# Second attention layer: the stacked transposes take turns with the scores in two PSUM rings, and the query-major ring has four banks

## The chip, the cores and the metric

The kernel runs on one core of a Trainium2 chip. The metric is the device time of one execution in microseconds (us), as the median of three runs. The core has a matrix engine (PE, TensorE; its weight loads are listed as PEld), a vector engine (DVE), an activation engine (ACT), a general one (POOL) and a queue engine for transfers (SP). Matrix products land in PSUM, which has eight banks of 512 float32 columns; DVE and ACT carry them from there to SBUF.

## What is computed

Two layers over x of shape 2 x 1024 x 512. In each, a layer norm feeds an attention and a gate, and x + attention * silu(gate) goes on. The first layer has 32 heads of size 128 and a band mask; the second, which the change touches, has 32 query heads of size 16 over 8 key groups and a causal mask:

```python
q = (x @ Wq).reshape(b, t, N_HEADS, HEAD_DIM).transpose(0, 2, 1, 3)      # 32 heads of 16
k = (x @ Wk).reshape(b, t, N_KV, HEAD_DIM).transpose(0, 2, 1, 3)         # 8 groups
q = _apply_rope(q, cos, sin); k = _apply_rope(k, cos, sin)
k_h = jnp.repeat(k, GROUP_SIZE, axis=1); v_h = jnp.repeat(v, GROUP_SIZE, axis=1)
scores = jnp.einsum('bhqd,bhkd->bhqk', q, k_h) / math.sqrt(HEAD_DIM)
scores = jnp.where(causal[None, None], jnp.finfo(scores.dtype).min, scores)
attn = jax.nn.softmax(scores, axis=-1)
ctx = jnp.einsum('bhqk,bhkd->bhqd', attn, v_h)
return ctx.transpose(0, 2, 1, 3).reshape(b, t, D_OUT) @ Wo
```

## The kernel before

The program handles the two batches one after the other: first layer, second layer, output. Engines run hand-written instruction lists and meet at semaphores; nothing reorders them, so each list's order is the order in the code.

In the second layer every score is computed twice. The **query-major** pass has queries on the partitions: DVE takes each row's maximum (`maximum`, L1522 for a full block of 512 keys, L1519 for the block that holds the diagonal), and `max_rows` (L1530 to L1534) writes the negated maxima into the stacked query tile `q_st`. The **key-major** pass has keys on the partitions and adds that maximum inside the product, so that ACT can apply the exponential right out of PSUM (`exp1`, L1171) and the result `p1` is already the stationary side's partner for the product with the values (`pv1`, L921).

Both passes read operands that have been transposed. POOL stacks high and low parts of q and k in `k_st` and `q_st`; PE transposes four 128 x 128 blocks into one bank (`stack_T`, L887), and one engine copies the bank to SBUF: ACT (L1164) for the keys ("K", into kT1), for the queries with the maximum ("T2", into qTb) and for the early "T1"; DVE (L1510) for the other "T1", the queries without the maximum (into qTa). A stack comes in two halves of 512 columns.

PSUM in this stage, by bank: KM = 0 to 2 is a ring for key-major scores, QM = 3 to 5 a ring for query-major scores, X1 = 6 is the one bank of all stacks, Y1 = 7 collects the value product. A score may be written when the score three places earlier in its own ring has been consumed (semaphore `km_exp` or `qm_max`); a stack when the stack before it has been copied (`x_evac`).

The stage runs thus. A **prologue** computes the 72 query-major scores of the first three head pairs, with fourteen stack halves in between and, at its end, the first eight key-major scores. Then come eight **groups** g = 0 to 7 of twelve **steps** c = 0 to 11. PE's list of a step is: four times one key-major score `k` of the chunk two steps ahead and one query-major score `q` of a later head pair, alternating (k0 q0 k1 q1 k2 q2 k3 q3; k and q use different halves of the array's rows); then at most one stack half, by the table X_STEP (T2 at c = 0, 1, 7, 8; K at c = 2, 3; T1 at c = 4, 5, 9, 10); then `pv1` of this step's chunk. ACT's list of a step is four exponentials, then the copy of a K or T2 half, and after c = 3 and c = 11 the copy of the value product (L1177). DVE's list is four maxima, `max_rows` where a pair ends (c = 5, 11), the copy of a T1 half, and at c = 3 and c = 4 of groups 2, 4 and 6 a `divide_half` (a reciprocal over 512 columns, L1541, and a product, L1543). Chunks are 512, 384, 256, 128, 512, 512, 512, 512, 512, 384, 256 and 128 columns wide for c = 0 to 11. No query-major scores are left for the second half of group 6 and for group 7.

Of the kernel before, what the change touches and what calls it, by code (L numbers as in the profile page):

```python
# [14 lines left out]
P = 128  # L15
# [25 lines left out]
def build(nc, a, out):  # L41

    ctx = ExitStack()
    with ctx:
# [112 lines left out]
        with phd:  # L157
# [27 lines left out]
            nm1 = sbuf(phd, "nm1", [P, 2, 2, 2, NT])  # L185
            junk = sbuf(phd, "junk", [P, 3, 512], BF)
            o_st = sbuf(phd, "o_st", [P, 2, 512])
# [18 lines left out]

            "wo1_loaded", "kst_ready", "qst_ready", "x_psum", "x_evac", "qm_psum", "qm_max", "nm_ready",
            "km_psum", "km_exp", "p_masked", "v1_ones", "pv1_psum", "pv1_evac", "o_moved0", "o_moved1", "ctx_ready", "y_psum", "y_ready", "y_stored0", "y_stored1",
# [5 lines left out]
            "sync": ("y_stored0", "y_stored1", "o_moved0", "o_moved1",),  # L214
            "vector": ("y_ready", "xT_lo_done", "qm_max", "ctx_ready", "qkv_evac", "ffn_lin", "g0_lin",),
            "scalar": ("x_evac", "km_exp", "pv1_evac",),
            "gpsimd": (),
# [119 lines left out]
        NE = GQ * CH  # L337
        KM, QM, X1, Y1 = 0, 3, 6, 7

# [14 lines left out]

        def x_list():

            pre = [(what, g, p, half) for what, g, p in X_PRE for half in range(2)]
            return pre + [(what, g + dg, p, half) for g in range(NQ1) for what, dg, p, half in X_STEP.values() if g + dg < NQ1]

        X_ORDER = {x: n for n, x in enumerate(x_list())}  # L360
        XB = len(X_ORDER)

        def x_turn(g, c):
# [9 lines left out]
        def qm_entry(e):  # L373

            return (1 - e % 2,) + q_chunks()[e // 2]

        block = ctx.enter_context(nc.Block())
# [109 lines left out]
        def _(pool):  # L487
# [26 lines left out]
            for b in range(B):  # L514
# [98 lines left out]
                def mask_diagonal(g, c):  # L613

                    pool.wait_ge(s["km_exp"], ONE + NE * NQ1 * b + NE * g + GQ * (c + 1))
# [17 lines left out]
                whole = slice(0, NT)  # L633
                pool.wait_ge(s["x_psum"], XB * b + X_ORDER["T2", 0, 1, 1] + 1)
                k_stack(2, whole, True)
                q_stack_hi(2, whole)
                q_stack_lo(2, whole, True)
                for g in range(NQ1):
                    for c in DIAG:
                        mask_diagonal(g, c)  # L640
                        if g + 3 < NQ1 and c == 9:
                            pool.wait_ge(s["x_psum"], XB * b + X_ORDER["T2", g + 1, 1, 1] + 1)
# [8 lines left out]
        def _(pe):  # L651
# [27 lines left out]
            for b in range(B):  # L679
# [190 lines left out]

                E0, V0, P0 = NE * NQ1 * b, NT * b, 2 * NQ1 * b

                def stack_T(x):

                    what, g, p, half = x
                    n = X_ORDER[x]
                    pe.wait_ge(s["x_evac"], ONE + XB * b + n)
                    if what == "K":
# [5 lines left out]
                    for i in range(4):  # L884
                        t = 4 * half + i
                        src = k_st[:, g % 2, t, :, :] if what == "K" else q_st[:, g % 2, t, 2 * p:2 * p + 2, :]
                        last = pe.matmul(psum[:, X1, i * P:(i + 1) * P].bitcast(R), src.rearrange("p a n -> p (a n)"),  # L887
                                         ident_r[:], start=True, stop=True, is_transpose=True)
                    last.then_inc(s["x_psum"], 1)

                def q_scores(g, p, e):

                    n = 2 * CH * (2 * g + p) + e
# [3 lines left out]
                    pe.matmul(psum[:, QM + n % 3, 0:w], qTa[rows, p, i * P:(i + 1) * P], kT1[rows, g % 3, k0:k0 + w],  # L897
                              start=True, stop=True).then_inc(s["qm_psum"], 1)

                def k_scores(g, c, j):  # L900

                    n = NE * g + GQ * c + j
# [3 lines left out]
                    pe.matmul(psum[:, KM + n % 3, 0:w], kT1[rows, g % 3, i * P:(i + 1) * P],  # L906
                              qTb[rows, 2 * (g % 2) + j // 2, q0:q0 + w], start=True, stop=True).then_inc(s["km_psum"], 1)

                def pv1(g, c):
# [5 lines left out]
                    else:  # L915
                        pe.wait_ge(s["km_exp"], ONE + E0 + NE * g + GQ * (c + 1))
                    if i == 0:
# [11 lines left out]
                for what, g, p in (("K", 0, 0), ("T1", 0, 0), ("T1", 0, 1), ("K", 1, 0)):  # L929
                    for half in range(2):  # L930
                        stack_T((what, g, p, half))
                    if what == "T1":
                        if p == 0:
                            pe.wait_ge(s["x_evac"], ONE + XB * b + X_ORDER["T1", 0, 0, 1] + 1)
                        for e in range(12 * p, 12 * p + 12):
                            q_scores(0, 0, e)
                for e in range(2 * CH):
                    q_scores(0, 1, e)
                    if e in (6, 10):
                        stack_T(("T1", 1, 0, (e - 6) // 4))  # L940
                    if e in (16, 20):
                        stack_T(("T2", 0, 0, (e - 16) // 4))
                for e in range(2 * CH):
                    q_scores(1, 0, e)
                    if e in (6, 10):
                        stack_T(("T2", 0, 1, (e - 6) // 4))
                    if e == 12:
                        pe.wait_ge(s["x_evac"], ONE + XB * b + X_ORDER["T2", 0, 1, 1] + 1)
                    if e >= 16:
                        k_scores(0, (e - 16) // GQ, (e - 16) % GQ)  # L950

                for g in range(NQ1):
                    for c in range(CH):
                        nxt = (g, c + 2) if c + 2 < CH else (g + 1, c + 2 - CH)
                        if c + 2 == CH and g + 1 < NQ1:
                            pe.wait_ge(s["x_evac"], ONE + XB * b + X_ORDER["T2", g + 1, 1, 1] + 1)
                        if c == CH // 2 and g + 2 < NQ1:
                            pe.wait_ge(s["x_evac"], ONE + XB * b + X_ORDER["T1", g + 2, 0, 1] + 1)
                        if c == 0 and 0 < g < NQ1 - 1:
                            pe.wait_ge(s["x_evac"], ONE + XB * b + X_ORDER["T1", g + 1, 1, 1] + 1)  # L960
                        q = qm_turn(g, c)
# [23 lines left out]
        def _(act):  # L985
# [12 lines left out]
            for b in range(B):  # L998
# [156 lines left out]
                act.wait_ge(s["ffn_done"], NT * (b + 1))  # L1155
                E0, P0 = NE * NQ1 * b, 2 * NQ1 * b

                def stack_evac(x):
# [3 lines left out]
                    dst = {"K": kT1[:, g % 3, cols], "T1": qTa[:, p, cols], "T2": qTb[:, 2 * (g % 2) + p, cols]}[what]  # L1162
                    act.wait_ge(s["x_psum"], XB * b + X_ORDER[x] + 1)
                    act.activation(dst, psum[:, X1, :], ACT.Copy).then_inc(s["x_evac"], 1)  # L1164

                def exp1(g, c, j):

                    n = NE * g + GQ * c + j
                    act.wait_ge(s["km_psum"], E0 + n + 1)
                    w = k_chunks()[c][2]  # L1170
                    act.activation(p1[:, c % 3, j, 0:w], psum[:, KM + n % 3, 0:w], ACT.Exp).then_inc(s["km_exp"], 1)  # L1171

# [12 lines left out]
                for g in range(NQ1):  # L1185
                    for c in range(CH):
                        nxt = (g, c + 2) if c + 2 < CH else (g + 1, c + 2 - CH)
                        for j in range(GQ):
# [10 lines left out]
        def _(dve):  # L1199
# [50 lines left out]
            for b in range(B):  # L1250
# [252 lines left out]

                E0 = NE * NQ1 * b

                def stack_evac(x):

                    what, g, p, half = x
                    dve.wait_ge(s["x_psum"], XB * b + X_ORDER[x] + 1)
                    dve.tensor_copy(qTa[:, p, 512 * half:512 * half + 512], psum[:, X1, :]).then_inc(s["x_evac"], 1)  # L1510

                def maximum(g, p, e):

                    n = 2 * CH * (2 * g + p) + e
                    h, i, k0, w = qm_entry(e)
                    dve.wait_ge(s["qm_psum"], E0 + n + 1)
                    src, dst = psum[:, QM + n % 3, 0:w], nm1[:, p, h, k0 // 512, i:i + 1]
                    if k0 + w == (i + 1) * P:
                        last = dve.tensor_tensor_reduce(junk[:, n % 3, 0:w], src, mask_q[:, 512 - w:512], 1.0, -3.0e38,  # L1519
                                                        ALU.add, ALU.max, dst)  # L1520
# [126 lines left out]
```

## Time and profile before

| what | value |
|---|---|
| median of 3 runs | 3824.14 us (3821.58 to 3833.95) |
| the profiled execution, its own time | 3818.77 us |
| its span (first to last instruction) | 3816.7 us |
| PE / PEld / DVE / ACT / POOL busy | 93 / 74 / 69 / 49 / 34 % of the span |
| mean granted clock of PE | 0.932 |
| score stage of the second layer, batch 0 | 1532.6 to 1901.8 us |
| the same, batch 1 | 3422.9 to 3783.6 us |

The profile is of one execution. In its rows the idle time before an instruction stands in brackets with what ended it. A granted clock of 1.00 means 2.4 GHz, 0.50 means 1.2 GHz; a number between is a stretch with some of each. In the table by windows each engine's busy time stands with its number of instructions, then the mean granted clock and the transfers' share.

### The profile page before, as it was taken

To read this page: it belongs to the slowest core of one execution; us is meant where nothing else is said; L and a number is where in the kernel's file an instruction comes from. 1 tells how busy PE (TensorE), PEld (TensorE's weight loads), DVE (VectorE), ACT (ScalarE), POOL (GpSimd) and SP (SyncE) were. 2 spreads that over 40 slices of the span, in tenths; PEclk is the share of its full clock that TensorE was granted. 3 is DMA by queue.
4 is the path that set the end of the run, shared out by engine and by line. 5 is a ranking of instruction groups with operands and counts; after the bars stand their busy time and mean duration, and the time that the engine had idled before them with its cause. 6 is when DMAs were issued, how large, how long until landed. Compare 5 with 4: busy or idle time off the path is not lost.

```text
span 3816.7 us, 57957 instructions
## 1 busy us (share of the span) xinstructions
PE 3554.9 (93%) x21648; PEld 2814.3 (74%) x21648; DVE 2638.3 (69%) x4921; ACT 1865.8 (49%) x3820; POOL 1285.6 (34%) x1321
## 2 busy tenths in 40 slices
PE   6899999999999997888889999999999999978889
PEld 5688888888888886444367888888888888864443
DVE  5677767767776776777366776777677677767882
ACT  1455555555555551366414555555455555414663
POOL 2534343433434303222125343444334343041210
PEclk8999999999999998688679999999999999987996
DMA  4211110111111010000022110111101010100000
GB/s 148 69 29 37 29 39 20 40 34 29 39 26 42 23 45 31 15 15 15 14 86 70 26 40 23 44 30 31 37 23 45 23 40 22 49 36 9 13 17 31
DMA packets 75575, 136.59 MB, mean 36 GB/s; under 512 B 12962, under 2 KB 13732, under 8 KB 74788
## 3 DMA queue, kind: packets, MB, share of 16 engines
q1 hardware_dynamic: 72932, 127.65, 11.9%
q10 hardware_dynamic: 2368, 5.24, 0.4%
q8 instruction: 176, 2.88, 0.3%
q14 instruction: 99, 0.81, 0.1%
HBM read 73.08 MB, written 9.44 MB: 22 GB/s over the span
## 4 chain that ended last, share of the span: by engine, by line
PE 84%; DVE 9%; issue 3%; ACT 3%; DMA 1%; POOL 0%; DVEq 0%; SPq 0%; ACTq 0%; POOLq 0%
PE psum L228 20%; PE psum L230 19%; PE psum L229 19%; PE psum L782 10%; PE psum L921 4%; PE psum L906 3%; DVE junk L1519 2%; PE psum L897 2%; PE psum L887 2%; DVE nm L1522 2%; PE psum L979 2%; ACT p L1171 1%; PE psum L771 1%; DVE sumT L1541 1%; DVE probs L1383 1%
## 5 line engine op out<-in xcount | busy, mean ns | idle before, releaser
L1392 DVE TENSOR_TENSOR pT_lo<-psum,pT_hi 128x512 fp32r<-128x512 f32 (+1 forms) x1024 | 590.5, 618 | 475.5 <-ACT pT_hi L1098 475.5
L1089 ACT ACTIVATE probs<-psum,stat 128x896 f32<-128x896 f32 x512 | 518.7, 1013 | 333.4 <-DVE stat L1375 331.5
L1098 ACT ACTIVATE pT_hi<-psum 128x512 fp32r<-128x512 f32 (+1 forms) x1024 | 501.0, 544 | 317.0 <-PE psum L782 307.3
L1375 DVE TENSOR_REDUCE stat<-psum 128x1 f32<-128x896 f32 x512 | 553.2, 1081 | 2.7 <-PE psum L230 2.5
L228 PE MATMUL psum<-pT_hi,v_lo 128*128 128x256 f32 x1792 | 500.7, 279 | 3.9 <-issue 3.7
L1383 DVE TENSOR_SCALAR probs<-probs,stat 128x896 f32<-128x896 f32 x512 | 491.0, 959 | 18.2
L230 PE MATMUL psum<-pT_hi,v_hi 128*128 128x256 f32 x1792 | 501.1, 280 | 0.0
L229 PE MATMUL psum<-pT_lo,v_hi 128*128 128x256 f32 x1792 | 498.8, 278 | 0.0
L782 PE MATMUL psum<-ident,probs 128*128 128x128 f32 x3584 | 475.9, 273 | 0.3
L228 PE MATMUL psum<-kT_hi,qT_lo 128*128 128x512 f32 (+1 forms) x1024 | 459.8, 449 | 6.9 <-ACT probs L1089 6.9
L545 POOL TENSOR_TENSOR qT_lo<-q_f,qT_hi 128x512 fp32r<-128x512 f32 x128 | 172.1, 1345 | 845.9 <-ACT qT_hi L1033 845.9
L1171 ACT ACTIVATE p<-psum 128x512 f32<-128x512 f32 (+3 forms) x768 | 324.4, 500 | 218.0 <-PE psum L906 214.9
L782 PEld LDWEIGHTS psum<-ident,probs 128*128 128x128 f32 x3584 | 408.6, 140 | 19.9 <-issue 0.6
L230 PE MATMUL psum<-kT_hi,qT_hi 128*128 128x512 f32 (+1 forms) x1024 | 376.0, 367 | 0.0
L229 PE MATMUL psum<-kT_lo,qT_hi 128*128 128x512 f32 (+1 forms) x1024 | 371.7, 363 | 0.0
L228 PEld LDWEIGHTS psum<-pT_hi,v_lo 128*128 128x128 f32 x1792 | 337.6, 188 | 13.0 <-issue 8.0
L906 PEld LDWEIGHTS psum<-qTb,kT 64*128 64x128 f32 x768 | 141.8, 222 | 272.5 <-ACT p L1171 135.9
L229 PEld LDWEIGHTS psum<-pT_lo,v_hi 128*128 128x128 f32 x1792 | 336.4, 188 | 5.0
L230 PEld LDWEIGHTS psum<-pT_hi,v_hi 128*128 128x128 f32 x1792 | 338.2, 189 | 0.0
L906 PE MATMUL psum<-qTb,kT 64*128 64x512 f32 (+3 forms) x768 | 278.4, 463 | 41.5 <-ACT p L1171 36.8
L897 PE MATMUL psum<-kT,qTa 64*128 64x512 f32 (+3 forms) x768 | 274.4, 472 | 41.4 <-DVE nm L1519 24.5
L535 POOL TENSOR_TENSOR q_f<-raw,cosT 128x512 f32<-128x512 f32 x128 | 204.5, 1597 | 179.9 <-ACT raw L1027 170.4
(234 smaller groups left out, 7231.1 us busy)
## 6 DMA issues: line engine op xcount, KB each, us to landing
swp<-raw SPq DMA_DIRECT2D x320, 128.0 KB, 2.3
w_st<-in_wq SPq DMA_DIRECT2D x64, 256.0 KB, 2.6
w_st<-in_wo SPq DMA_DIRECT2D x64, 256.0 KB, 2.6
pr_x<-in_x SPq DMA_DIRECT2D x1, 4096.0 KB, 14.0
xn<-in_x ACTq DMA_DIRECT2D x2, 2048.0 KB, 9.5
w_st<-in_wk SPq DMA_DIRECT2D x16, 256.0 KB, 2.6
w_st<-in_wv SPq DMA_DIRECT2D x16, 256.0 KB, 2.6
g_scratch<-xn SPq DMA_DIRECT2D x2, 2048.0 KB, 8.6
```

What stands on the lines that cost most here:

```text
L228: pe.matmul(dst, ll, rh, start=start, stop=False)
L229: pe.matmul(dst, lh, rl, start=False, stop=False)
L230: return pe.matmul(dst, lh, rh, start=False, stop=stop)
L782: last = pe.matmul(psum[:, TA + i // 4, (i % 4) * P:(i % 4 + 1) * P], probs[:, t % 3, i * P:(i + 1) * P], ident[:], start=True, stop=True, ...
L897: pe.matmul(psum[:, QM + n % 3, 0:w], qTa[rows, p, i * P:(i + 1) * P], kT1[rows, g % 3, k0:k0 + w], start=True, stop=True).then_inc(s["qm_ ...
L906: pe.matmul(psum[:, KM + n % 3, 0:w], kT1[rows, g % 3, i * P:(i + 1) * P], qTb[rows, 2 * (g % 2) + j // 2, q0:q0 + w], start=True, stop=Tr ...
L1089: act.activation(probs[:, t % 3, :], psum[:, 2 * (t % 2):2 * (t % 2) + 2, :] .rearrange("p a n -> p (a n)")[:, 0:KEYS], ACT.Exp, bias=stat ...
L1098: act.activation(pT_hi[:, (t // 2) % 2, 4 * k:4 * k + n, (t % 2) * P:(t % 2 + 1) * P], psum[:, TA + k, 0:n * P].rearrange("p (k n) -> p k ...
L1171: act.activation(p1[:, c % 3, j, 0:w], psum[:, KM + n % 3, 0:w], ACT.Exp).then_inc(s["km_exp"], 1)
L1375: dve.tensor_reduce(stat[:, 0, t % 4:t % 4 + 1], psum[:, 2 * (t % 2):2 * (t % 2) + 2, :] .rearrange("p a n -> p (a n)")[:, 0:KEYS], AX.X, ...
L1383: dve.tensor_scalar(probs[:, t % 3, :], probs[:, t % 3, :], stat[:, 2, t % 4:t % 4 + 1], None, ALU.mult)\
L1392: dve.tensor_tensor(pT_lo[dst], psum[:, TA + k, 0:n * P].rearrange("p (k n) -> p k n", k=n), pT_hi[dst].bitcast(F), ALU.subtract).then_inc ...
```

## The change

Bank X1 and its semaphores `x_psum` and `x_evac` are gone. QM has four banks, 3 to 6 (NQM = 4); KM keeps three (NKM = 3). `ring_orders` lists what passes through each ring, in PE's order: K, T2 and the prologue's T1 go through the key-major ring, and are counted with the exponentials in `km_psum` and `km_exp`; the T1 halves of the loop go through the query-major ring, counted with the maxima in `qm_psum` and `qm_max`. An entry n may be written when entry n - 3 (key-major) or n - 4 (query-major) of its ring has been consumed. Waits that asked for a finished stack copy now ask for its place in its ring (`stacked`). `junk`, the maxima's scratch tile, has four slots.

No instruction is added, removed or moved on any engine; banks and waits change. On PE, in group 1 of batch 0 at c = 1, these rows stand before (k is L906, q is L897, a T2 half L887, the value product L921):

```order
L906 MATMUL psum<-qTb,kT 128x128 [waits km_exp]
L897 MATMUL psum<-kT,qTa 128x384 [waits qm_max]
L887 MATMUL psum<-ident_r,q_st 128x128 [waits nm_ready,x_evac]
L887 MATMUL psum<-ident_r,q_st 128x128 x3
L921 MATMUL psum<-p,v_st 32x384 [waits p_masked]
```

and these after it:

```order
L930 MATMUL psum<-qTb,kT 128x128 [waits km_exp]
L921 MATMUL psum<-kT,qTa 128x384 [waits qm_max]
L911 MATMUL psum<-ident_r,q_st 128x128 [waits nm_ready,km_exp]
L911 MATMUL psum<-ident_r,q_st 128x128 x3
L952 MATMUL psum<-p,v_st 32x384 [waits p_masked]
```

The order is the same; the stack's first transpose waits for an exponential of its own step in place of an earlier copy, and the wait on `qm_max` is for a maximum one place further back.

The core of the diff:

```diff
-        KM, QM, X1, Y1 = 0, 3, 6, 7
+        KM, QM, Y1 = 0, 3, 7
+        NKM, NQM = 3, 4
...
+        def ahead(g, c):
+
+            return (g, c + 2) if c + 2 < CH else (g + 1, c + 2 - CH)
+
+        def ring_orders():
+
+            kr = [(what, g, p, half) for what, g, p in X_PRE for half in range(2)]
+            kr += [("S", 0, c, j) for c in range(2) for j in range(GQ)]
+            qr = [("S", g, p, e) for g, p in ((0, 0), (0, 1), (1, 0)) for e in range(2 * CH)]
+            for g in range(NQ1):
+                for c in range(CH):
+                    gn, cn = ahead(g, c)
+                    if gn < NQ1:
+                        kr += [("S", gn, cn, j) for j in range(GQ)]
+                    q = qm_turn(g, c)
+                    if q:
+                        qr += [("S", q[0], q[1], q[2] + j) for j in range(GQ)]
+                    x = x_turn(g, c)
+                    if x:
+                        (qr if x[0] == "T1" else kr).append(x)
+            return {x: n for n, x in enumerate(kr)}, {x: n for n, x in enumerate(qr)}
...
                     what, g, p, half = x
-                    n = X_ORDER[x]
-                    pe.wait_ge(s["x_evac"], ONE + XB * b + n)
+                    if x in Q_RING:
+                        n = Q_RING[x]
+                        need(pe, "qm_max", Q1 + n - NQM + 1)
+                        bk = QM + n % NQM
+                    else:
+                        n = K_RING[x]
+                        need(pe, "km_exp", K0 + n - NKM + 1)
+                        bk = KM + n % NKM
...
-                    pe.wait_ge(s["qm_max"], ONE + E0 + max(n - 2, 0))
+                    need(pe, "qm_max", Q1 + n - NQM + 1)
...
-                    pe.wait_ge(s["km_exp"], ONE + E0 + max(n - 2, 0))
+                    need(pe, "km_exp", K0 + n - NKM + 1)
...
+                def stacked(x):
+
+                    if x in Q_RING:
+                        pe.wait_ge(s["qm_max"], Q1 + Q_RING[x] + 1)
+                    else:
+                        pe.wait_ge(s["km_exp"], K0 + K_RING[x] + 1)
...
                         if c == CH // 2 and g + 2 < NQ1:
-                            pe.wait_ge(s["x_evac"], ONE + XB * b + X_ORDER["T1", g + 2, 0, 1] + 1)
+                            stacked(("K", g + 2, 0, 1))
+                            stacked(("T1", g + 2, 0, 1))
...
-                    act.wait_ge(s["x_psum"], XB * b + X_ORDER[x] + 1)
-                    act.activation(dst, psum[:, X1, :], ACT.Copy).then_inc(s["x_evac"], 1)
+                    n = K_RING[x]
+                    act.wait_ge(s["km_psum"], K0 + n + 1)
+                    act.activation(dst, psum[:, KM + n % NKM, :], ACT.Copy).then_inc(s["km_exp"], 1)
...
-                    dve.wait_ge(s["x_psum"], XB * b + X_ORDER[x] + 1)
-                    dve.tensor_copy(qTa[:, p, 512 * half:512 * half + 512], psum[:, X1, :]).then_inc(s["x_evac"], 1)
+                    n = Q_RING[x]
+                    dve.wait_ge(s["qm_psum"], Q1 + n + 1)
+                    dve.tensor_copy(qTa[:, p, 512 * half:512 * half + 512], psum[:, QM + n % NQM, :]).then_inc(s["qm_max"], 1)
```

## Rows read from the trace of the kernel before

**Rows 1.** Windows, batch 0 (prologue, groups 1, 2, 6): us; five engines' busy time; PEclk; DMA.

```profile
1532.59:1583.29 50.70, 41.98 (x137) 24.64 (x137) 36.64 (x125) 11.45 (x21) 7.82 (x23) 0.54 0.07 21
...
1621.73:1656.66 34.93, 30.99 (x237) 15.66 (x233) 27.46 (x91) 24.20 (x57) 9.66 (x18) 1.00 0.07 16
1656.66:1703.71 47.05, 42.54 (x236) 20.14 (x232) 35.24 (x95) 24.76 (x57) 9.64 (x18) 0.67 0.05 12
...
1820.60:1866.66 46.06, 38.99 (x188) 15.22 (x185) 21.05 (x52) 23.93 (x55) 5.09 (x8) 0.64 0.05 12
```

**Rows 2.** The same table, batch 1: groups 2 and 3.

```profile
3547.45:3589.28 41.83, 34.54 (x236) 17.01 (x232) 35.10 (x95) 24.21 (x57) 9.66 (x18) 0.92 0.05 13
3589.28:3625.63 36.35, 32.32 (x237) 16.12 (x233) 27.44 (x91) 24.15 (x57) 9.63 (x18) 0.95 0.07 16
```

**Rows 3.** Timeline of PE, batch 0: group 1 c = 0, 1; group 2 c = 0.

```profile
1622.91 0.38 PE L906 MATMUL psum<-qTb,kT 64*128 64x256 f32 x1 [0.27 <-ACT p L1171]
1623.51 0.50 PE L897 MATMUL psum<-kT,qTa 64*128 64x512 f32 x1 [0.21 <-DVE nm L1522]
1623.94 0.53 PE L887 MATMUL psum<-ident_r,q_st 128*128 128x128 f32 x4
1624.40 1.06 PE L921 MATMUL psum<-p,v_st 128*32 128x512 f32 x8
...
1625.84 0.57 PE L906 MATMUL psum<-qTb,kT 64*128 64x128 f32 x2
1626.68 0.44 PE L897 MATMUL psum<-kT,qTa 64*128 64x384 f32 x1 [0.27 <-DVE nm L1522]
...
1659.34 1.94 PE L921 MATMUL psum<-p,v_st 128*32 128x512 f32 x8
```

**Rows 4.** Timeline of DVE, group 1, the first two maxima of c = 0.

```profile
1622.78 1.27 DVE L1522 TENSOR_REDUCE nm<-psum 128x1 f32<-128x512 f32 x2
```

**Rows 5.** Timeline of PE, group 1, the last scores of c = 7, 8, 9.

```profile
1644.24 0.43 PE L906 MATMUL psum<-qTb,kT 64*128 64x384 f32 x1 [0.17 <-ACT p L1171]
1644.50 0.43 PE L897 MATMUL psum<-kT,qTa 64*128 64x384 f32 x1
...
1647.19 0.38 PE L906 MATMUL psum<-qTb,kT 64*128 64x256 f32 x1
1647.62 0.38 PE L897 MATMUL psum<-kT,qTa 64*128 64x256 f32 x1
...
1650.67 0.32 PE L897 MATMUL psum<-kT,qTa 64*128 64x128 f32 x1 [0.27 <-DVE nm L1522]
```

**Rows 6.** Timeline of ACT, group 1, the four exponentials of c = 2.

```profile
1628.84 2.07 ACT L1171 ACTIVATE p<-psum 128x512 f32<-128x512 f32 x4 [0.61 <-PE psum L906]
```

**Rows 7.** Timeline of PE, group 1, the K half of c = 2.

```profile
1629.93 0.55 PE L887 MATMUL psum<-ident_r,k_st 128*128 128x128 f32 x4
```

**Rows 8.** Timeline of PE, group 6 of batch 0: c = 4, 5 and start of 6.

```profile
1834.16 0.49 PE L906 MATMUL psum<-qTb,kT 64*128 64x512 f32 x1 [0.48 <-ACT p L1171]
1837.51 0.68 PE L897 MATMUL psum<-kT,qTa 64*128 64x384 f32 x1 [2.85 <-DVE nm L1519]
...
1845.71 1.22 PE L906 MATMUL psum<-qTb,kT 64*128 64x512 f32 x3
```

**Rows 9.** Timeline of DVE, group 6: reciprocal, then the first maximum after it.

```profile
1832.73 3.35 DVE L1541 RECIPROCAL sumT<-sumT 128x512 f32<-128x512 f32 x1
...
1836.76 0.69 DVE L1519 CUSTOM_DVE_ANT_0 junk<-psum,mask_q 128x512 bf16<-128x512 f32 x1
```

**Rows 10.** Waits in the prologue of batch 0: us in total, times, longest.

```profile
DVE nm L1522 <- PE psum L897: 9.5, 3, 5.5
...
DVE junk L1519 <- PE psum L897: 4.1, 9, 0.7
```

**Rows 11.** Timeline of POOL, prologue, the stacked queries of key group 0.

```profile
1534.73 0.32 POOL L609 TENSOR_TENSOR q_st<-q,q_st 128x64 fp32r<-128x64 f32 x1
```

**Rows 12.** Timeline of PE, prologue of batch 0, the first query-major scores.

```profile
1537.79 1.22 PE L897 MATMUL psum<-kT,qTa 64*128 64x512 f32 x3 [0.69 <-ACT qTa L1164]
```

More of the change, by code:

```diff
@@ L353, in build @@
                   5: ("T1", 2, 0, 1), 7: ("T2", 1, 1, 0), 8: ("T2", 1, 1, 1), 9: ("T1", 2, 1, 0), 10: ("T1", 2, 1, 1)}
[L355 to L361, printed above, removed]
         def x_turn(g, c):
@@ L375, in qm_entry @@
             return (1 - e % 2,) + q_chunks()[e // 2]
+        def ahead(g, c):
[16 more added lines that the diff above has]
+            return {x: n for n, x in enumerate(kr)}, {x: n for n, x in enumerate(qr)}
+        K_RING, Q_RING = ring_orders()
+        NKR, NQR = len(K_RING), len(Q_RING)
         block = ctx.enter_context(nc.Block())
@@ L942, in _ @@
                         stack_T(("T2", 0, 0, (e - 16) // 4))
+                stacked(("T1", 1, 0, 1))
                 for e in range(2 * CH):
@@ L1155, in _ @@
                 act.wait_ge(s["ffn_done"], NT * (b + 1))
[L1156 removed]
+                K0, P0 = NKR * b, 2 * NQ1 * b
                 def stack_evac(x):
@@ L1162, in stack_evac @@
                     dst = {"K": kT1[:, g % 3, cols], "T1": qTa[:, p, cols], "T2": qTb[:, 2 * (g % 2) + p, cols]}[what]
-                    act.wait_ge(s["x_psum"], XB * b + X_ORDER[x] + 1)
-                    act.activation(dst, psum[:, X1, :], ACT.Copy).then_inc(s["x_evac"], 1)
+                    n = K_RING[x]
+                    act.wait_ge(s["km_psum"], K0 + n + 1)
+                    act.activation(dst, psum[:, KM + n % NKM, :], ACT.Copy).then_inc(s["km_exp"], 1)
                 def exp1(g, c, j):
-                    n = NE * g + GQ * c + j
-                    act.wait_ge(s["km_psum"], E0 + n + 1)
+                    n = K_RING["S", g, c, j]
+                    act.wait_ge(s["km_psum"], K0 + n + 1)
                     w = k_chunks()[c][2]
-                    act.activation(p1[:, c % 3, j, 0:w], psum[:, KM + n % 3, 0:w], ACT.Exp).then_inc(s["km_exp"], 1)
+                    act.activation(p1[:, c % 3, j, 0:w], psum[:, KM + n % NKM, 0:w], ACT.Exp).then_inc(s["km_exp"], 1)
                 def out_evac(g, half):
@@ L1501, in _ @@
                 dve.drain()
-                E0 = NE * NQ1 * b
+                Q1 = NQR * b
                 def stack_evac(x):
                     what, g, p, half = x
-                    dve.wait_ge(s["x_psum"], XB * b + X_ORDER[x] + 1)
-                    dve.tensor_copy(qTa[:, p, 512 * half:512 * half + 512], psum[:, X1, :]).then_inc(s["x_evac"], 1)
+                    n = Q_RING[x]
+                    dve.wait_ge(s["qm_psum"], Q1 + n + 1)
+                    dve.tensor_copy(qTa[:, p, 512 * half:512 * half + 512], psum[:, QM + n % NQM, :]).then_inc(s["qm_max"], 1)
                 def maximum(g, p, e):
-                    n = 2 * CH * (2 * g + p) + e
+                    n = Q_RING["S", g, p, e]
                     h, i, k0, w = qm_entry(e)
-                    dve.wait_ge(s["qm_psum"], E0 + n + 1)
-                    src, dst = psum[:, QM + n % 3, 0:w], nm1[:, p, h, k0 // 512, i:i + 1]
+                    dve.wait_ge(s["qm_psum"], Q1 + n + 1)
+                    src, dst = psum[:, QM + n % NQM, 0:w], nm1[:, p, h, k0 // 512, i:i + 1]
                     if k0 + w == (i + 1) * P:
-                        last = dve.tensor_tensor_reduce(junk[:, n % 3, 0:w], src, mask_q[:, 512 - w:512], 1.0, -3.0e38,
+                        last = dve.tensor_tensor_reduce(junk[:, n % NQM, 0:w], src, mask_q[:, 512 - w:512], 1.0, -3.0e38,
                                                         ALU.add, ALU.max, dst)
```

43 lines of the change are left out of this document (22 added, 21 removed).

## The prediction, made before the changed kernel ran

> **What bounds the kernel now.** I read the page first: PE is busy 93% of the span and the chain of waits is nearly all PE, but that is an average over the first layer, which the change doesn't touch. The change lives in the two score stages of the second layer, 369 us and 361 us by the table of the front section, so I cut these by prologue and group with the table by windows [rows 1, 2], then read PE's timeline inside one group [rows 3, 5] and looked up in the timelines of DVE and ACT [rows 4, 6] what each gap waited for.
>
> A group at full clock takes 34.93 us, and no engine fills it: DVE has 27.46, ACT 24.20 us of work [rows 1]. It is a chain across engines, in PE's order: first score, its exponential or maximum, the fourth score, the stack half, the value product, next step. Which wait is last in it changes from step to step. At c = 0 the fourth key-major score (k3) starts at 1622.91, when an exponential has freed its bank; the fourth query-major score (q3) stands behind it and starts only at 1623.51, when DVE has done this step's first maximum; stack and value product queue behind that at 1623.94 [rows 3]. DVE began that maximum late, at 1622.78, after `max_rows`, and needs 1.27 us for two [rows 4]. At c = 1 the last k starts about 1626.09 (two in 0.57 us from 1625.84, the second 0.25 later) and q3 at 1626.68 [rows 3]; at c = 7, 8, 9 q3 is late again [rows 5]. In the steps with wide exponentials (c = 2 to 6) k3 is the late one, and q3 follows at once.
>
> **The change part by part.** No instruction's duration changes; only waits do, so each term is a wait that goes or comes.
>
> *Query-major ring of four.* q3 then needs a maximum of the step before, which is done. It starts with k3, and stack, product and next step move up by the difference: c = 0, 1623.51 - 1622.91 = 0.60 us; c = 1, 1626.68 - 1626.09 = 0.59; c = 7, 0.26; c = 8, 0.43 [rows 3, 5]. At c = 9 the stack is a T1 half, which in the new ring itself needs this step's first maximum; it can then start when q3 starts now, at 1650.67, and gains q3's own time, about 0.26 of its 0.32 us [rows 5]. Together 2.14 us a group.
>
> *Stack halves in the key-major ring.* A K or T2 half now needs the second exponential of its own step. At c = 2 the four exponentials begin at 1628.84 and take 2.07 us, so one every 0.48 and the second is done near 1628.84 + 0.48 + 0.62 = 1629.94; the K half starts today at 1629.93 [rows 6, 7]. With the semaphore that is 0.04 us later; the same at c = 3: +0.09 together. At c = 0, 1, 7, 8 the exponentials are narrower and earlier than k3 ends, so nothing. The copies come after the fourth exponential on ACT, as today, and free a bank that the next step asks for at its third k; ACT has 10 us to spare in a group [rows 1], so I take nothing, with one ACT interval (0.48 us) per half as the upper bound. Per group this leaves -2.05 us; twelve groups (0 to 5 in both batches): **-24.6 us**.
>
> *Divisions.* In groups 2 and 4 the two divisions keep DVE busy without a gap until the T1 copy for which c = 6 waits, so a bank more moves nothing there. In group 6 no T1 half follows. There PE stands at q3 of c = 4 from 1834.16 to 1837.51, for DVE's first maximum (1836.76) after a reciprocal of 3.35 us, and c = 6 starts at 1845.71 [rows 8, 9]. With four banks that q3 goes at 1834.16; the product is done and c = 5 begins near 1835.6 (0.43 us for the scores, 1.0 for the product); its q0 to q3 wait for the four maxima of c = 4, which end from 1837.5 to 1839.1; c = 6 begins near 1839.1 + 0.4 + 1.87 = 1841.4 at the low clock. That is 4.4 us, and with c = 0 and 1 as above 5.6 a batch: **-11.2 us**.
>
> *Prologue.* Here the maxima set the pace: DVE works 36.64 of 50.70 us [rows 1] and waits for PE 9.5 us in three long gaps, of which 5.5 is the start, and 4.1 us in nine short ones of up to 0.7 [rows 10]. The first four stack halves no longer wait for each other's copy; but q_st is ready only at 1535.05 [rows 11], so T1's first half can't start before, and the first score moves from 1537.79 [rows 12] to about 1537.0 (two halves, two copies of 0.60): 0.8 us. The two other long gaps (4.0 us) stand around pairs of stack halves whose second half waits 0.69 us for a copy; without that wait and with one more score in the ring each shrinks by about 1.1. The short gaps are shorter than one more maximum (0.3 to 0.7 us) would cover; I take 3.6 of 4.1. Sum 6.6 a batch (bounds 1.9 with the start and half of the pairs alone, 8.9 with all gaps): **-13.2 us**.
>
> *Clock.* Group 2 takes 47.05 us in batch 0 at a mean clock of 0.67, and 41.83 in batch 1 at 0.92; group 4 the same; group 3 takes 36.35 in batch 1 and 34.93 at full clock, group 5 the same [rows 1, 2]. In batch 0 the level falls to 1.2 GHz at c = 0 of group 2, where the product takes 1.94 us instead of 1.06 [rows 3], right after c = 11 and c = 0, the two steps in which PE has least to stream and waits for q3. The change takes 0.6 us of waiting out of this place. So I expect no fall there: 2 x 5.2 + 2 x 1.4 = **-13.2 us**, the least certain term. The falls during the divisions of groups 2, 4 and 6 stay, and group 7 stays at 1.2 GHz.
>
> For this term one section speaks against me. The Trainium skill, page "TensorE: Matmul & The Clock Gate", section "A second HAM failure mode: psum-queue depth-cycling", says that a kernel that cycles through PSUM banks idles in bits between groups of matmuls and so oscillates between the two clock levels. By that rule the falls stay with a ring of any depth and the sum is 13 us smaller; it is the first rival below. The trace agrees that the level changes many times in these stages and not in the dense first layer.
>
> Sum: 24.6 + 11.2 + 13.2 + 13.2 = 62.2 us off the profiled execution's 3818.8, which gives 3756.6. The median of the runs lies 5.4 us above that execution, so the forecast is **3762 us**, 1.6% faster.
>
> **The rivals.**
> *The clock keeps falling.* As above, or at other steps, since each fall depends on how the steps lie. For it: both batches run the same steps and fall at different places. Against: the thinnest place gets denser. It costs the clock term, 3775 us, and up to 3790 if three more groups go low for as long as group 2 of batch 0.
> *The new wait on the exponential is the late one.* 40 K and T2 halves a batch; if each is exposed by one ACT interval, 80 x 0.48 = 38 us come back: 3800. Against: the rows of c = 2 put it at 0.04.
> *DVE's rate, not the ring, holds q3.* Then the wait turns up one score later and only prologue and start gain: 3824 - 13 = 3811. Against: DVE idles 7.5 us in a group of 34.93 [rows 1].
> *Slower.* The key-major ring jams: each half waits for its second exponential (0.48) and in the next step the third k for the half's copy (0.60), which stands behind four exponentials on ACT. 80 x 1.08 = 86 us against 62 gained: 3848. It decides from 0.78 us per half on. Against: behind that third k stands the fourth, which waits for the next step's first exponential anyway [rows 3], so the copy may be late by that much and cost nothing.
> *No effect.* PE's list keeps its order, so the edit can only act through the waits; they are in the built list.
>
> **How the numbers follow.** Forecast 62%, with a range of its own of 3747 to 3777 (prologue bounds, +-7; c = 7 to 9 and group 6, +-5; the clock within a group, +-5). Clock keeps falling 20%; new wait exposed 9%; DVE's rate 4%; slower 4%; no effect 1%. To leave out no more than two in ten, the range reaches through the clock rival and some of the exposed wait: 3742 to 3794. A measurement of this kernel tells about 0.3%, 11 us, from no change. Faster by more than that: 62 + 20 + 9 and half of DVE's 4, 93%; within 3%; slower 4%.
>
> **What would show it.** In the changed profile group 1 should take 32.9 us at clock 1.00, with k3 and q3 of c = 0 starting together; the gaps before L897 ended by DVE should be gone outside the prologue and groups 2, 4 and 6; the prologue should take 44 us; c = 4 of group 6 should run through and c = 5 wait; groups 3 and 5 should be alike in both batches. I am wrong on the ring if PE shows new idle time before the stack halves, ended by ACT; on the clock if group 2 of batch 0 still shows 0.67; on the prologue if DVE's short gaps are still there.

## The result, and the profile after

The changed kernel takes 3758.73 us (median; 3757.55 to 3759.33) against 3823.78 for the kernel before on the same chip. The ratio is 0.9824, with a 95% interval of 0.9807 to 0.9842: 1.8% faster. The forecast was 3762, in a range of 3742 to 3794. The profiled execution took 3759.33 us, 59.4 less than that of before.

In the changed kernel a key-major score is L930, a query-major one L921, a stack's transposes are L911, the value product L952, an exponential L1206, ACT's copies L1199, the maxima L1558 (full block) and L1555 (diagonal), and the reciprocal L1577.

The table by windows, columns as in [rows 1] (the last number is the transfers' GB/s): batch 0 with the prologue and groups 1, 2, 3, 6 and 7, then group 2 and 3 of batch 1.

```profile
1531.41:1573.99 42.58, 37.81 (x136) 24.22 (x137) 35.67 (x124) 10.95 (x21) 7.76 (x23) 0.55 0.07 25
...
1608.34:1644.27 35.93, 33.60 (x237) 15.68 (x233) 27.71 (x91) 24.11 (x57) 9.66 (x18) 0.86 0.06 16
1644.27:1684.64 40.37, 33.99 (x236) 15.61 (x232) 35.14 (x95) 24.10 (x57) 9.63 (x18) 0.83 0.06 14
1684.64:1717.38 32.74, 29.58 (x236) 14.26 (x232) 27.53 (x91) 24.09 (x57) 9.67 (x18) 1.00 0.07 18
...
1790.84:1830.28 39.44, 35.38 (x189) 14.26 (x186) 21.47 (x52) 24.05 (x55) 5.08 (x8) 0.68 0.06 14
1830.28:1865.37 35.09, 32.69 (x139) 10.63 (x136) 4.05 (x2) 17.65 (x43) 4.44 (x7) 0.50 0.07 16
...
3502.63:3544.57 41.94, 35.54 (x236) 16.06 (x232) 35.24 (x95) 24.20 (x57) 9.63 (x18) 0.80 0.05 13
3544.57:3577.29 32.72, 29.54 (x237) 14.26 (x234) 27.52 (x91) 24.09 (x57) 9.67 (x18) 1.00 0.07 18
```

The reader is to see three things. The prologue is 8.1 us shorter than in [rows 1]. A group that runs at full clock takes 32.7 us, where it took 34.93. And group 1, which ran at 1.00 before, is now at 0.86 and takes 35.93: the clock took back more than the ring gave it.

The timeline of PE in group 1 shows both sides. Here are c = 0 and 1, as in [rows 3], the K half of c = 2, as in [rows 7], then c = 4; behind the gap stands group 6, c = 4 and 5, as in [rows 8].

```profile
1609.54 0.38 PE L930 MATMUL psum<-qTb,kT 64*128 64x256 f32 x1 [0.26 <-ACT p L1206]
1609.54 0.50 PE L921 MATMUL psum<-kT,qTa 64*128 64x512 f32 x1
1609.97 0.54 PE L911 MATMUL psum<-ident_r,q_st 128*128 128x128 f32 x4
1610.44 1.06 PE L952 MATMUL psum<-p,v_st 128*32 128x512 f32 x8
...
1611.88 0.56 PE L930 MATMUL psum<-qTb,kT 64*128 64x128 f32 x2
1612.19 0.44 PE L921 MATMUL psum<-kT,qTa 64*128 64x384 f32 x1
...
1615.49 0.53 PE L911 MATMUL psum<-ident_r,k_st 128*128 128x128 f32 x4
...
1622.04 1.94 PE L952 MATMUL psum<-p,v_st 128*32 128x512 f32 x8
...
1802.10 0.49 PE L930 MATMUL psum<-qTb,kT 64*128 64x512 f32 x1 [0.48 <-ACT p L1206]
1802.11 0.44 PE L921 MATMUL psum<-kT,qTa 64*128 64x384 f32 x1
1802.52 1.07 PE L952 MATMUL psum<-p,v_st 128*32 128x512 f32 x8
...
1805.44 0.58 PE L921 MATMUL psum<-kT,qTa 64*128 64x256 f32 x1 [1.42 <-DVE nm L1555]
```

At c = 0 the fourth scores of both kinds start together at 1609.54; in [rows 3] they stood 0.60 us apart. At c = 1 the wait for DVE is gone. In c = 4 the value product takes 1.94 us in place of 1.06, which is the mark of the 1.2 GHz level: this fall is new. In group 6, c = 4 runs through, and c = 5 now has the wait for the division.

Which waits PE has left, by the table of waits of PE (us in total, times, longest), from the first step of group 0 to the last of group 7 in batch 0; first before, then after.

```profile
PE psum L906 <- ACT p L1171: 17.0, 62, 0.7
PE psum L897 <- DVE nm L1519: 9.5, 6, 2.8
PE psum L897 <- DVE nm L1522: 4.0, 16, 0.3
```

```profile
PE psum L930 <- ACT p L1206: 17.3, 66, 0.5
PE psum L911 <- DVE nm L1555: 8.2, 4, 2.4
PE psum L911 <- DVE nm L1558: 1.6, 6, 0.3
...
PE psum L921 <- DVE nm L1555: 1.4, 1, 1.4
```

The sixteen short waits of a query-major score are gone; six remain, now before a T1 half, 0.27 us each (those of c = 9). The long ones of the divisions have only moved, in groups 2 and 4 from the score to the T1 half behind it, in group 6 to the next step's score: 9.5 us before, 8.2 + 1.4 after. No line has a stack waiting for ACT.

### The profile page after: what moved, and what is told of

It is laid out like the page before. It is cut to its first block, busy times and chain, and to the rows that moved or that the text cites. A ratio compares the mean times of both kernels' runs of the same rounds, so it can differ in the third digit from the quotient of the medians.

```text
span 3757.4 us, 57955 instructions
## 1 busy us (share of the span) xinstructions
PE 3510.9 (93%) x21648; PEld 2789.5 (74%) x21648; DVE 2637.6 (70%) x4921; ACT 1862.0 (50%) x3820; POOL 1285.0 (34%) x1321
## 4 chain that ended last, share of the span: by engine, by line
PE 81%; DVE 7%; issue 4%; ACT 4%; POOL 2%; DMA 1%; POOLq 0%; DVEq 0%; SPq 0%; ACTq 0%
PE psum L228 19%; PE psum L230 19%; PE psum L229 19%; PE psum L800 10%; PE psum L952 5%; PE psum L930 4%; ACT p L1206 2%; PE psum L911 2%; PE psum L789 1%; PE psum L921 1%; DVE sumT L1577 1%; DVE nm L1558 1%; DVE junk L1555 1%; PE psum L1013 1%; DVE probs L1418 1%
## 5 line engine op out<-in xcount | busy, mean ns | idle before, releaser
L1206 ACT ACTIVATE p<-psum 128x512 f32<-128x512 f32 (+3 forms) x768 | 324.8, 502 | 197.7 <-PE psum L930 195.7
L930 PEld LDWEIGHTS psum<-qTb,kT 64*128 64x128 f32 x768 | 139.2, 216 | 266.5 <-ACT p L1206 141.7
L930 PE MATMUL psum<-qTb,kT 64*128 64x512 f32 (+3 forms) x768 | 277.1, 458 | 40.4 <-ACT p L1206 35.4
L921 PE MATMUL psum<-kT,qTa 64*128 64x512 f32 (+3 forms) x768 | 261.9, 463 | 9.1 <-DVE nm L1558 3.9
```

The lines of the kernel that those rows point to most:

```text
L921: pe.matmul(psum[:, QM + n % NQM, 0:w], qTa[rows, p, i * P:(i + 1) * P], kT1[rows, g % 3, k0:k0 + w], start=True, stop=True).then_inc(s["q ...
L930: pe.matmul(psum[:, KM + n % NKM, 0:w], kT1[rows, g % 3, i * P:(i + 1) * P], qTb[rows, 2 * (g % 2) + j // 2, q0:q0 + w], start=True, stop= ...
L1206: act.activation(p1[:, c % 3, j, 0:w], psum[:, KM + n % NKM, 0:w], ACT.Exp).then_inc(s["km_exp"], 1)
```

## The experiments

**Three banks in the query-major ring.** The stacks pass through the rings, and bank 6 is left empty.

```diff
-        NKM, NQM = 3, 4
+        NKM, NQM = 3, 3
```

> The changed kernel with NQM = 3: the stacks still pass through the two rings, but the query-major ring has three banks and bank 6 is not used. If the fourth bank carries the gain inside the groups, the fourth query-major score waits for its own step's first maximum again: a group at full clock goes from 32.7 back to about 34.9 us, group 6 stands in c = 4 again (+5.6 a batch) and groups 2 and 4 of batch 0 may fall to the low clock at c = 0 again; only the prologue keeps a part of its gain. Time 3785 to 3810 us. If the passing of the stacks through the rings is what gains (no stack waits for an earlier stack's copy), the time stays within 6 us of the changed kernel's 3759 and the groups stay at 32.7.

Measured: 3830.46 us, ratio to before 1.0005 (0.9989 to 1.0022). Windows of prologue, group 1 and group 2, and PE's last scores of c = 0 in group 1:

```profile
1531.71:1579.54 47.83, 40.92 (x137) 24.17 (x137) 36.64 (x125) 11.04 (x21) 7.82 (x23) 0.54 0.07 22
1621.20:1656.75 35.55, 31.50 (x237) 15.84 (x234) 27.71 (x91) 24.21 (x57) 9.69 (x18) 1.00 0.07 16
1656.75:1704.18 47.43, 42.59 (x237) 20.47 (x234) 35.52 (x96) 24.77 (x57) 9.66 (x18) 0.68 0.05 12
```

```profile
1622.39 0.38 PE L930 MATMUL psum<-qTb,kT 64*128 64x256 f32 x1 [0.26 <-ACT p L1206]
1622.99 0.49 PE L921 MATMUL psum<-kT,qTa 64*128 64x512 f32 x1 [0.22 <-DVE nm L1558]
```

The first theory holds, and more strongly than I put it: without the fourth bank nothing is left of the gain. The 0.60 us between the fourth scores are back to the hundredth. A full-clock group takes 35.55 us, 0.6 more than before: with three banks the T1 halves in the ring cost c = 9 and c = 10 (3.13 and 2.98 us by the starts of the steps, against 2.79 and 2.74). Passing the stacks through the rings gains only in the prologue, 50.70 to 47.83. And the clock falls at c = 0 in all of groups 2 to 5 of both batches (4.6 to 5.1 us for that step in place of 3.7), more often than before. Group 0 stays at 1.2 GHz up to c = 4 and takes 41.67 us (38.44 before). I had expected 3785 to 3810; the miss is this clock and the T1 halves.

**The bank in the other ring.**

```diff
-        KM, QM, Y1 = 0, 3, 7
-        NKM, NQM = 3, 4
+        KM, QM, Y1 = 0, 4, 7
+        NKM, NQM = 4, 3
```

> The changed kernel with the spare bank in the key-major ring: banks 0 to 3 for it, 4 to 6 for the query-major one (NKM = 4, NQM = 3). If what counts is which wait is last in a step, the fourth query-major score waits for DVE again at c = 0, 1, 7, 8, 9 and a full-clock group takes about 34.7 us; in c = 2 to 6 the key-major score starts earlier, but the value product waits for the fourth exponential all the same, so little comes of it. Time 3780 to 3805 us, near the run with three and three. If a bank is worth the same in either ring, about 3759.

Measured: 3774.22 us, ratio 0.9862 (0.9846 to 0.9879), below my bounds. Windows of group 1 and of group 7:

```profile
1620.24:1655.27 35.03, 30.56 (x236) 16.22 (x232) 27.62 (x91) 23.93 (x58) 9.64 (x18) 1.00 0.07 16
...
1851.43:1872.64 21.21, 20.50 (x140) 7.32 (x136) 4.04 (x2) 17.17 (x44) 4.66 (x7) 0.92 0.11 26
```

In the groups it does as little as expected: 35.03 us at full clock against 35.55 with three and three. What I had not thought of is group 7, which has no query-major scores: 21.21 us at a clock of 0.92, against 35.09 at 0.50 in the changed kernel. That is 13.9 us a batch, half of what this run gains on the run with three and three. Another 8.4 a batch come from group 6 (36.56 us against 44.92), all of it from c = 6 on, where query-major scores are also missing. So a bank is worth something in either ring, in different places, and group 7, which I had written off as "stays at 1.2 GHz", is worth more than any other.

**Work in place of the wait at c = 0.** In the kernel before, in groups 2 and 4, the four T2 transposes are done once more between the fourth key-major and the fourth query-major score.

```diff
...
                                 k_scores(*nxt, j)
+                            if j == GQ - 1 and c == 0 and g in (2, 4):
+                                stack_T(x_turn(g, c), False)
                             if q:
```

> The kernel before, its rings unchanged; at c = 0 of groups 2 and 4 the four transposes of the T2 half are done once more ahead of the fourth query-major score, in the 0.6 us in which PE waits for it there (the same data into the same bank, written again right after). If the clock falls at c = 0 of groups 2 and 4 of batch 0 because PE has little to stream there, these two falls go: the groups take about 41.8 us in place of 47.05, and the time is about 3811 us. If the falls hang on something else (how the steps lie in time, or waiting before c = 0), they stay and the time is 3824, give or take 5.

Measured: 3822.42 us, ratio 0.9987 (0.9974 to 1.0). Windows of groups 2, 4 and 5 of batch 0:

```profile
1656.98:1699.33 42.35, 35.83 (x242) 17.82 (x238) 35.17 (x96) 24.20 (x57) 9.69 (x18) 0.88 0.05 13
1734.24:1777.43 43.19, 36.49 (x241) 18.19 (x237) 35.10 (x95) 24.34 (x57) 9.66 (x18) 0.84 0.06 13
1777.43:1818.88 41.45, 38.80 (x238) 19.17 (x234) 27.51 (x92) 24.73 (x57) 5.37 (x9) 0.75 0.06 13
```

Groups 2 and 4 have no fall at c = 0 and take 42.35 and 43.19 us in place of 47.05 [rows 1] and 47.03: the wait there had its part in the falls. It does not decide alone: in batch 1 of the kernel before, groups 2 and 4 pass the same c = 0, with the same wait, at full clock (3.68 us). And group 5 of batch 0, which ran 34.92 before, now falls at its own c = 0 and takes 41.45. The time, 3811 by the first theory and 3824 by the second, shows no change clear of noise: where one fall is taken away, the next thin place may get one.

**The divisions later.** The six half divisions of groups 2, 4 and 6 move behind DVE's last maximum; `sumU` holds the sums of the two later pairs of groups.

```diff
+            sumU = sbuf(phd, "sumU", [P, 2, S])
...
-                            sp.wait_ge(s["ctx_ready"], ONE + NQ1 * b + max(g - 2, 0))
+                            sp.wait_ge(s["ctx_ready"], ONE + NQ1 * b)
...
-                        if g % 2 == 0 and g > 0 and c in (3, 4):
-                            divide_half(g // 2 - 1, c - 3)
-                for half in range(2):
-                    divide_half(NQ1 // 2 - 1, half)
+                for n in range(NQ1 // 2):
+                    for half in range(2):
+                        divide_half(n, half)
```

> The changed kernel with the six half divisions of groups 2, 4 and 6 moved behind DVE's last maximum (after c = 5 of group 6); sumT gets four slots in place of two, so that nothing is overwritten. DVE is idle there for about 49 us a batch and the divisions take 24.6. If the divisions alone make groups 2 and 4 long (40.4 to 41.9 us against 32.7 for groups 3 and 5), these four groups go to 32.7 (-33 us) and c = 0 to 5 of group 6 lose their stall and low clock (-6 a batch): about 3714 us. If the clock falls at c = 4 whether or not a division is there (as in group 1 of the changed kernel), a part of it stays: 3725 to 3745. If the end of a batch comes to wait for the late divisions, the last step or the output gets longer by up to 10 us a batch.

Measured: 3709.03 us, ratio 0.9683 (0.9669 to 0.9698). Windows of groups 1, 2, 4 and 6 of batch 0, then what PE waits for from group 0 to 7:

```profile
1608.18:1644.14 35.96, 33.64 (x236) 15.70 (x232) 27.71 (x91) 24.12 (x57) 9.66 (x18) 0.86 0.07 16
1644.14:1676.85 32.71, 29.52 (x237) 14.27 (x234) 27.53 (x91) 24.10 (x57) 9.64 (x18) 1.00 0.07 17
1709.54:1742.25 32.71, 29.53 (x236) 14.26 (x232) 27.54 (x91) 24.10 (x57) 9.66 (x18) 1.00 0.07 17
1774.95:1804.00 29.05, 25.48 (x189) 10.65 (x185) 26.77 (x55) 23.05 (x55) 5.08 (x8) 1.00 0.08 19
```

```profile
PE psum L931 <- ACT p L1207: 19.5, 71, 0.5
...
PE psum L912 <- DVE nm L1559: 1.6, 6, 0.3
```

The first theory holds, and the time is 5 us below it: with no division in the way, groups 2 to 5 all take 32.7 us, and the 8.2 us of waiting before the T1 halves are gone. Group 6 gains 10.4 us, more than I said, because its second half now also runs at full clock. Group 1 still falls at c = 4, in both batches, with no division near. The end does not grow in exchange: behind the last value product of batch 1 the kernel takes 33.0 us in place of 32.6.

**A filler in group 7.** The kernel with late divisions; one more product of 512 columns per key-major score from c = 6 of group 6 on, whose result nobody reads.

```diff
...
+                def filler(j):
+
+                    if j == 0:
+                        pe.wait_ge(s["qm_max"], Q1 + NQR)
+                    pe.matmul(psum[:, QM + j % NQM, :], qTa[0:HS, 0, 0:P], kT1[0:HS, 0, 0:512], start=True, stop=True)
...
+                            elif nxt[0] < NQ1:
+                                filler(j)
```

> The kernel with the late divisions, and from c = 6 of group 6 on one more product of 512 columns per key-major score, into a bank of the query-major ring that nobody reads any more (its result is not used). Group 7 takes 35.1 us at 1.2 GHz in the changed kernel, and 21.2 us mostly at full clock in the run whose key-major ring has four banks. If group 7 is slow because PE has too little to stream and so stays at the low clock, the filler brings the clock back: group 7 goes to 22 to 27 us (the filler's 40 products cost at most 0.21 us each), and the time from 3709 to 3680 to 3695. If it is the ring of three that holds group 7, whatever the clock, the filler only adds work: at the low clock 40 x 0.43 = 17 us a batch more, 3709 to 3743.

Measured: 3684.43 us, ratio 0.9629 (0.9612 to 0.9647). Group 7 of batch 0:

```profile
1807.29:1831.79 24.50, 24.27 (x179) 11.97 (x176) 13.88 (x8) 17.71 (x43) 4.52 (x7) 1.00 0.09 22
```

More work, less time: 24.50 us at a clock of 1.00 in place of 35.2 at 0.51. Group 6, which had the full clock already, pays 0.8 us for its share of the filler (29.83 against 29.05). The ring of three doesn't hold group 7 at 35 us; the clock does.

**The K halves of group 1 twice.** The kernel with late divisions; the transposes of c = 2 and c = 3 in group 1 are done twice into the same bank.

```diff
...
                         if x_turn(g, c):
+                            if g == 1 and c in (2, 3):
+                                stack_T(x_turn(g, c), False)
                             stack_T(x_turn(g, c))
```

> The kernel with the late divisions; in group 1 the transposes of the two K halves at c = 2 and c = 3 are done twice, one after the other into the same bank. In the run with the late divisions the clock falls at c = 4 of group 1 in both batches, though groups 2 to 5 run the same steps and do not fall; group 1 takes 35.9 us in place of 32.7. If the fall comes from c = 2 and c = 3 being thin, it goes: group 1 takes about 33.1 us, the time is 3709 - 5.6 = about 3703. If the place is a matter of when the clock rose before, the fall stays or moves to another step or group: 3709 to 3712.

Measured: 3699.60 us, ratio 0.9666 (0.9647 to 0.9684). Group 1 of batch 0 and of batch 1:

```profile
1608.25:1641.41 33.16, 30.03 (x244) 14.92 (x240) 27.54 (x91) 24.28 (x57) 9.66 (x18) 1.00 0.07 17
3434.42:3467.58 33.16, 30.02 (x244) 14.91 (x240) 27.52 (x91) 24.28 (x57) 9.63 (x18) 1.00 0.07 17
```

The fall at c = 4 goes in both batches and comes up nowhere else in groups 2 to 5: 2.8 us each, which is 5.6 of the 9.4 by which the median fell. The rest lies outside the change: from the end of batch 0's stage to the start of batch 1's this run takes 4.1 us less than the run with late divisions. In the profiles without the doubling (changed kernel, late divisions, filler, seven banks) group 1 has a fall in all eight batches; in the two with it, this and the last, in none of four. Whether the added work does it, or the shift in time that comes with it, these runs cannot tell.

**All seven banks at the end.** The kernel with late divisions; from c = 7 of group 6 on the key-major ring takes banks 0 to 6.

```diff
...
+        WIDE = -(-K_RING["S", NQ1 - 2, 9, 0] // NKM) * NKM
+        NALL = NKM + NQM
+
+        def k_bank(n):
+
+            return KM + (n % NKM if n < WIDE else (NKM + n - WIDE) % NALL)
+
+        def k_free(n):
+
+            return n - (NKM if n < WIDE else NALL) + 1
...
-                    need(pe, "km_exp", K0 + n - NKM + 1)
+                    need(pe, "km_exp", K0 + k_free(n))
+                    if n == WIDE:
+                        pe.wait_ge(s["qm_max"], Q1 + NQR)
...
```

> The kernel with the late divisions; from the scores issued at c = 7 of group 6 on, when no query-major score is left, the key-major ring takes all seven banks 0 to 6. If group 7 is held by a ring of three (each of its key-major scores waits for an exponential), it runs as in the run with four key-major banks or better: 19 to 21.2 us at full clock in place of 35.2, and c = 7 to 11 of group 6 gain up to 1 us; time about 3709 - 28 = 3681. If the four-bank run owes its group 7 to something else (its steps before, the clock's phase), group 7 stays near 35 us and the time at 3709.

Measured: 3666.83 us, ratio 0.9582 (0.9568 to 0.9596), with the next run the best of all. Group 6 and 7 of batch 0, and group 7 of batch 1:

```profile
1775.95:1801.05 25.10, 23.11 (x188) 9.68 (x185) 22.89 (x53) 20.97 (x51) 4.85 (x7) 1.00 0.09 22
1801.05:1820.98 19.93, 16.53 (x140) 5.64 (x136) 17.96 (x10) 18.09 (x47) 5.38 (x8) 1.00 0.12 28
3611.37:3632.64 21.27, 17.87 (x140) 6.07 (x136) 17.98 (x10) 18.08 (x47) 5.37 (x8) 0.92 0.11 26
```

Group 7 takes 19.93 and 21.27 us and group 6 another 4 less, where I had said up to 1; that is more than half of the 14 us by which the time lies below 3681. Without filler the same clock comes back. The deeper ring lets PE run its scores together; here the four of c = 2 in group 7, first in the changed kernel, then in this one:

```profile
1836.39 1.22 PE L930 MATMUL psum<-qTb,kT 64*128 64x512 f32 x3
1837.87 0.79 PE L930 MATMUL psum<-qTb,kT 64*128 64x512 f32 x1 [0.26 <-ACT p L1206]
```

```profile
1805.83 0.73 PE L943 MATMUL psum<-qTb,kT 64*128 64x512 f32 x4
```

That the clock comes back because of this fits the filler's run; it was not tried by itself.

**The three together.** Late divisions, seven banks at the end, and the doubled K halves of group 1.

> The late divisions, the key-major ring of seven banks at the end and the doubled transposes of the two K halves of group 1, together (all results are used, nothing is left out). If the three effects are independent, group 1 takes 33.2 us in both batches in place of 35.9 and 33.9, group 7 stays at 20 to 21.3, and the time goes from 3667 to 3661, give or take 4. If the fall in group 1 depends on how the work lies in time, it may move to another step or group, and the time stays at 3667.

Measured: 3665.47 us, ratio 0.9587 (0.9563 to 0.9611): no different from the run before. Group 1 and group 7 of batch 0:

```profile
1609.68:1642.81 33.13, 30.03 (x244) 14.93 (x241) 27.52 (x91) 24.31 (x57) 9.67 (x18) 1.00 0.07 17
1798.80:1821.02 22.22, 18.67 (x140) 5.83 (x136) 18.67 (x10) 18.30 (x47) 5.75 (x8) 0.85 0.10 25
```

Group 1 gains its 2.8 us and group 7 loses 2.3 of them to new falls, at its c = 1 and c = 4. In batch 1 group 1 gains 0.8 and group 7, at 22.25 us, loses 1.0. The second theory, that falls move, is the right one here.

## Why the prediction was right, and where it was not

By stretch, both batches together, from the starts of the steps in the two profiled executions:

| stretch | predicted, us | measured, us |
|---|---|---|
| prologue | -13.2 | -16.6 |
| group 0 | -4.1 | -8.2 |
| group 1 | -4.1 | +0.3 |
| groups 2 and 4 | -18.6 (of it clock -10.4) | -14.8 |
| groups 3 and 5 | -11.0 (of it clock -2.8) | -11.5 |
| group 6 | -11.2 | -12.1 |
| group 7 | 0 | 0 |
| outside the two stages | 0 | +3.6 |
| sum | -62.2 | -59.3 |

*The ring of four* was right, step by step. At full clock c = 0, 1, 7, 8 and 9 gained 0.58, 0.54, 0.25, 0.43 and 0.27 us (predicted 0.60, 0.59, 0.26, 0.43, 0.26); c = 6 and c = 10 gave 0.15 and 0.08 that I had not counted. A group fell from 34.93 to 32.7, by 2.2 where I said 2.05. The first experiment shows that this is the bank and not the rearrangement: without it the same code is at 35.55.

*Stacks in the key-major ring* cost what [rows 6, 7] said. In c = 2 of the changed kernel ACT's exponentials start 0.53 us after the first score and the K half 1.67 us after it, and steps 2 and 3 are 0.03 and 0.06 us longer than before: together 0.09, as predicted. ACT's row for these exponentials:

```profile
1614.35 2.07 ACT L1206 ACTIVATE p<-psum 128x512 f32<-128x512 f32 x4 [0.61 <-PE psum L930]
```

The rivals on this wait, 3800 and 3848, are out: no idle time of PE before a stack is ended by ACT. The weight loads of the stacks do wait for exponentials (34 times in batch 0, 8.7 us), but PE has older products to run meanwhile. So is the rival on DVE's rate: groups without a division run at 32.7, and DVE is idle for 5 us of it.

*The divisions* behaved as said: nothing for groups 2 and 4, whose c = 4 to 6 take 17.3 us in batch 0 after as before (17.4); group 6 gained 6.6 and 5.4 where I said 5.6. Its c = 4 and 5 gave 4.3 us in both batches; I wrote 4.4 for them, and the times beside it give 4.3. The other 1.0 in batch 0 is a fall at c = 0 that went.

*The prologue* was mis-sized, 8.1 and 8.4 us against 6.6, inside its bounds. DVE's waits there, as in [rows 10]:

```profile
DVE nm L1558 <- PE psum L921: 5.8, 3, 4.5
DVE junk L1555 <- PE psum L921: 0.7, 1, 0.7
```

The start shrank by 1.0 (0.8 predicted), the two other long gaps together from 4.0 to 1.3 (I took 2.2 off, it was 2.7), the short ones from 4.1 to 0.7 (3.6 predicted, 3.4 measured). The last 1.0 stands in DVE's busy time, 35.67 us where [rows 1] has 36.64. By my estimate 0.6 of it is that in the trace maxima without a gap between them overlap by 0.08 us, and eight gaps are gone; the rest is work that now lies behind the start of group 0. With three banks the short gaps are all there

```profile
DVE junk L1555 <- PE psum L921: 4.1, 9, 0.7
```

and the prologue takes 47.83; so 5.2 of the 8.1 us are the fourth bank's.

*The clock* is the step that failed in part. What I named came: no fall at c = 0 of groups 2 and 4 of batch 0, and groups 3 and 5 alike in both batches. The bank is the likely cause: over all the profiles here, c = 0 of groups 1 to 6 loses the full clock in 21 of 48 passes with a query-major ring of three (four of them filled) and in 3 of 72 with four, of which 1 of 12 in the changed kernel. But I wrote the term as if the falls that I saw were the falls there are. The changed kernel has a new one at c = 4 of group 1 in both batches, which took back 3.2 and 1.5 us, and a short one at c = 0 of group 2 in batch 1 (3.94 us in place of 3.09); against that, group 0 reached full clock a step earlier and gained 4.1 a batch. Groups 2 and 4 of batch 1, already without a fall at c = 0, gained 1.8 us together in place of 4.1. The rival that the falls go on at other steps is thus half true. That the sum came out within 2.9 us of the forecast is in part luck, since what I had not counted stood on both sides: 4.1 more in group 0, 3.4 in the prologue and 1.4 in groups 3, 5 and 6, against 4.4 less in group 1, 3.8 in groups 2 and 4 and 3.6 outside. The 5.4 us by which the median lay above the profiled execution did not come again either: after the change the median lies 0.6 below it.

The rule that I set against this term, in the Trainium skill, page "TensorE: Matmul & The Clock Gate", section "A second HAM failure mode: psum-queue depth-cycling", ties the changes of level to the cycling through banks. The runs agree that such stretches change level often: mean clocks of 0.50 to 1.00 stand side by side in one stage. They differ from my reading that the depth doesn't matter: with three query-major banks c = 0 falls in four groups of each batch (first experiment), with four in one group of one batch, and with seven key-major ones group 7 is at 0.85 to 1.00 where it was at 0.50.

Outside the stages 3.6 us were lost where no instruction changed: the first stage begins 1.2 us earlier, but the stretch from its end to the start of batch 1's takes 1526.0 us against 1521.1, at a mean clock of 0.97 in both. In the other kernels it took 1521 to 1525. Why it varies was not tried.

## What to carry to other kernels

Find for each step of a chain across engines the wait that ends last, and give the spare bank to the ring whose wait that is; the same bank in the other ring left these groups at 35 us and helped elsewhere. Where a fixed block of work (here a division of 4 us, 3.35 and 0.69) stands in the list of the engine that the chain needs, a deeper ring only moves the wait; move the block to where its engine is idle. When a stretch runs at the low clock although its engine is nearly always busy, try to make it denser, by a deeper ring or even by work for nothing, and expect that a single fall may move rather than vanish: it did so in two of the three runs that went after one.

## What the runs showed of the hardware that was not expected

- Group 7 ran at 1.2 GHz with PE busy for 32.69 of 35.09 us, and at 2.4 GHz with 40 more products in 24.50 us. The low level can be what keeps a stretch slow, not its work.
- Groups 1 and 3 of the changed kernel run the same steps, equal within 0.02 us for c = 0 to 3; then the clock falls in group 1 and not in group 3. And up to group 6 of batch 0 the runs with late divisions, with the filler and with seven banks issue the same instructions, yet in group 1 the fall stands at c = 4, at c = 0 and at c = 4 again. What a group does is not all that decides; what else does was not settled.
- A fall that is removed can come back elsewhere: at c = 0 of group 5 (+6.5 us) when those of groups 2 and 4 were filled, at c = 1 and c = 4 of group 7 (+2.3 us) when that of group 1 was.
